# The attention sums of a graph network: one one-hot and one tile's values per engine

**Profile.** How to read it: one execution, slowest core, us unless ns; L and a number is a source line. 1 busy time by engine, 2 the same in 40 slices (tenths; PEclk the granted TensorE clock), 3 DMA queues, 4 the chain that set the end, 5 groups by cost and what they waited for, 6 DMA issues and landing times. The chain is left out here.

```text
span 3958.0 us, 59997 instructions
## 1 busy us (share of the span) xinstructions
PE 3069.0 (78%) x12431; PEld 2298.1 (58%) x12432; DVE 2119.6 (54%) x3964; ACT 1155.8 (29%) x2543; POOL 1129.8 (29%) x1245
## 2 busy tenths in 40 slices
PE   3755655653888869999997999999986777657979
PEld 2633333332555647777776777777775665544568
DVE  6355555556886254544423555555558864883231
ACT  1000000001886223333430000000009975653312
POOL 2155555551111010000003445445440002740023
PEclk9866676666999779999998999999998989988979
DMA  1577777774775010000003655555550000004134
GB/s 55 194 223 220 235 236 228 239 229 108 200 200 169 1 65 1 7 1 7 7 7 112 170 163 168 165 168 169 166 159 1 0 19 0 1 0 167 79 132 140
DMA packets 223965, 456.50 MB, mean 115 GB/s; under 512 B 30076, under 2 KB 113476, under 8 KB 222460
## 3 DMA queue, kind: packets, MB, share of 16 engines
q1 hardware_dynamic: 162814, 262.19, 21.5%
q0 software_dynamic: 61056, 193.06, 16.7%
HBM read 365.80 MB, written 90.33 MB: 115 GB/s over the span
## 5 line engine op out<-in xcount | busy, mean ns | idle before, releaser
L517 PE MATMUL bank<-scores_k,scores_hotT 128*128 x864 | 383.4, 589 | 305.0 <-DVE scores_hotT L547 181.1
L1643 PE MATMUL bank<-conv_w,conv_eT 128*128 128x256 f32 x2532 | 581.8, 379 | 0.0
L1591 POOL DMA_INDIRECT conv_h<-table_h,conv_ix x424 | 410.0, 967 | 415.1 <-ACT conv_ix L1580 318.5
L1643 PEld LDWEIGHTS bank<-conv_w,conv_eT 128*128 128x128 f32 x2532 | 482.0, 190 | 65.9
L517 PEld LDWEIGHTS bank<-scores_k,scores_hotT 128*128 128x128 f32 x864 | 224.3, 287 | 445.2 <-issue 413.8
L495 POOL DMA_INDIRECT x<-table_qv,scores_ix x324 | 306.4, 946 | 391.6 <-ACT scores_ix L485 291.2
L1387 ACT ACTIVATE area<-bank,nodes_bi,nodes_sc 128x320 f32<-128x320 f32 x320 | 197.5, 617 | 373.5 <-PE bank L1304 373.5
L1650 PE MATMUL bank<-conv_msg,conv_hot 128*128 128x256 f32 x848 | 228.5, 392 | 69.7 <-DVE conv_msg L1617 69.5
L906 PE MATMUL bank<-attend_pv,attend_hot 128*128 128x260 f32 x848 | 236.3, 403 | 56.6 <-POOL attend_pv L840 31.5
L1580 ACT ACTIVATE conv_ix<-src 128x2 int32 x212 | 43.2, 204 | 794.5 <-DVE conv_msg L1617 625.5
L1534 DVE SCALAR_TENSOR_TENSOR x<-bank,nodes_w,x 128x256 f32<-128x256 f32 x200 | 96.7, 484 | 320.0 <-PE bank L1313 320.0
(11 more groups left out here) (438 smaller groups left out, 5203.7 us busy)
## 6 DMA issues: line engine op xcount, KB each, us to landing
conv_eT<-in_edges SPq DMA_DIRECT2D x212, 384.0 KB
attend_v<-edge_v SPq DMA_DIRECT2D x212, 256.0 KB, 3.0
edge_v<-x SPq DMA_DIRECT2D x162, 256.0 KB
edge_v<-scores_qv SPq DMA_DIRECT2D x54, 256.0 KB
hidden_rows<-rows SPq DMA_DIRECT2D x25, 512.0 KB, 4.1
top_wd<-in_top_wd SPq DMA_DIRECT2D x8, 1024.0 KB, 12.2
conv_h<-table_h,conv_ix POOLq DMA_INDIRECT x424
x<-in_x SPq DMA_DIRECT2D x2, 3200.0 KB, 13.0
```

Of the source, the lines that this page charges most:

```text
L517: mm = nc.tensor.matmul(banks[u % UN][:, g * F:(g + 1) * F], hotT[:, u % UN, g * P:(g + 1) * P], k[:, bass.ds(t, 1), :].rearrange("p t f - ...
L1591: nc.gpsimd.indirect_dma_start(out=h[:, u, g, :], out_offset=None, in_=m.d_h, in_offset=bass.IndirectOffsetOnAxis(ap=ix[:, u * G + g:u * G ...
L1643: mm = nc.tensor.matmul(banks[u][:, g * F:(g + 1) * F], eT[:, u, g, c], w[:, c], start=c == 0, stop=c == EC - 1)
```

**Starting point.**

| | before |
|---|---|
| time, median of 3 runs | 3953.9 us (3950.02 to 3970.9) |
| the profiled execution's own time | 3959.73 us |
| its span in the profile | 3958.0 us |
| busy in 976 to 1260 us (the attention pass, 284 us) | PE 236.31, PEld 145.03, DVE 230.98, ACT 228.32, POOL 47.91 us |
| granted TensorE clock in that stretch | 0.98 |
| share of DMA in it | 0.71, 201 GB/s |

**Reference program.**

```python
def _L0_gnn_ref(feat, src, dst, Wq, bq, Wk, bk, Wv, bv, ...):
    q = (feat @ Wq.T + bq).reshape(n, H, D)          # n = 3125, H = 4, D = 64
    k = (feat @ Wk.T + bk).reshape(n, H, D)
    v = (feat @ Wv.T + bv).reshape(n, H, D)
    e = jnp.einsum('ehd,ehd->eh', q[src], k[dst]) * scale
    m = jax.ops.segment_max(e, dst, num_segments=n)
    ex = jnp.exp(e - m[dst])
    denom = jax.ops.segment_sum(ex, dst, num_segments=n)
    sa = ex / denom[dst]
    agg = jax.ops.segment_sum(sa[:, :, None] * v[src], dst, num_segments=n)
    rst = agg.reshape(n, H * D)
    ...
```

**Change tried.** The weigh of a step is split: VectorE multiplies the values of its first tile, GpSimd those of its second, behind its copy and behind the arrival of the values. The one-hots are split too: ScalarE makes that of the first tile (one distance and one relu, each 128x128), VectorE that of the second tile in one is-equal instruction (128x128), between its weigh and its keep. TensorE waits for two semaphores more at each step, SyncE for one more before it reloads a value buffer.

```diff
--- before.py
+++ after.py
@@ -771,11 +771,13 @@
         v = st.sb("v", [P, UN, G, F])
         pv = st.sb("pv", [P, UN, G, WIDE])
         minus = st.sb("minus", [P, ET])
-        far = st.sb("far", [P, UN, G * P])
+        far = st.sb("far", [P, UN, P])
         hot = st.sb("hot", [P, UN, G * P])
         weighted, multiplied, kept, hots, copied, own = (
             st.sem(x) for x in ("weighted", "multiplied", "kept", "hots", "copied", "own"))
         diff, exps, free, x_loaded = st.sem("diff"), st.sem("exps"), st.sem("free"), st.sem("x_loaded")
+        weighted_far, hots_far = st.sem("weighted_far"), st.sem("hots_far")
+        free_far = st.sem("free_far")
         arrived = [st.sem(f"arrived{u}") for u in range(UN)]
         with nc.Block() as block:
             @block.sync
@@ -785,6 +787,7 @@
                     for u in range(UN):
                         t, i = step_at(sp, m, r * UN + u)
                         sp.wait_ge(weighted, r * UN + (u + 1))
+                        sp.wait_ge(weighted_far, r * UN + (u + 1))
                         sp.sem_inc(free, 1)
                         sp.dma_start(v[:, u], m.d_v[u][:, bass.ds(i, G), :]).then_inc(arrived[u], 16)
                 sp.wait_ge(x_loaded, 16)
@@ -795,33 +798,30 @@
                 act.wait_ge(diff, 3)
                 nc.scalar.activation(m.probs[:], m.probs[:], ACT.Exp, scale=float(HD) ** -0.5).then_inc(exps, 1)
 
-                def distance(word, u, g):
+                def distance(word, u):
                     t, i = node_tile(act, word), edge_tile(act, word)
-                    nc.scalar.activation(far[:, u, g * P:(g + 1) * P], m.node_no[:, bass.ds(t * P, P)], ACT.Abs,
-                                         bias=minus[:, bass.ds(i + g, 1)]).then_inc(own, 1)
+                    nc.scalar.activation(far[:, u], m.node_no[:, bass.ds(t * P, P)], ACT.Abs,
+                                         bias=minus[:, bass.ds(i, 1)]).then_inc(own, 1)
 
                 def one_hot(r, u):
-                    act.wait_ge(own, r * (UN * G) + (G * u + G))
+                    act.wait_ge(own, r * UN + (u + 1))
                     act.wait_ge(multiplied, r * UN + (u + 1))
-                    nc.scalar.activation(hot[:, u], far[:, u], ACT.Relu, scale=-1.0, bias=1.0).then_inc(hots, 1)
+                    nc.scalar.activation(hot[:, u, 0:P], far[:, u], ACT.Relu, scale=-1.0, bias=1.0).then_inc(hots, 1)
 
                 def round_of(r, word, more):
 
                     for u in range(UN):
                         if more or u + 1 < UN:
                             act.wait_ge(hots, r * UN + (u + 2))
-                            distance(word, (u + 1) % UN, 0)
-                            later = word_at(act, m, r * UN + (u + 2)) if more or u + 2 < UN else word
-                            distance(word, (u + 1) % UN, 1)
-                            word = later
+                            distance(word, (u + 1) % UN)
+                            word = word_at(act, m, r * UN + (u + 2)) if more or u + 2 < UN else word
                         one_hot(r, u)
                     return word
                 last = last_round(act, m)
                 carried = act.alloc_register("attend_word")
                 word = word_at(act, m, 0)
-                distance(word, 0, 0)
+                distance(word, 0)
                 act.reg_mov(carried, word_at(act, m, 1))
-                distance(word, 0, 1)
                 with act.Fori(0, last) as r:
                     act.reg_mov(carried, round_of(r, act.snap(carried), True))
                 round_of(last, act.snap(carried), False)
@@ -830,6 +830,8 @@
             def _(pool):
                 pool.sem_inc(hots, UN)
                 pool.sem_inc(weighted, UN)
+                pool.sem_inc(weighted_far, UN)
+                pool.sem_inc(hots_far, UN)
                 pool.sem_inc(kept, UN)
                 pool.wait_ge(exps, 1)
                 with pool.Fori(0, rounds_of(pool, m)) as r:
@@ -838,6 +840,12 @@
                         t, i = step_at(pool, m, s)
                         pool.wait_ge(multiplied, s + 1)
                         nc.gpsimd.tensor_copy(pv[:, u, :, F:WIDE], m.probs[:, bass.ds(i, G), :]).then_inc(copied, 1)
+                        pool.wait_ge(arrived[u], r * 16 + 16)
+                        pool.sem_inc(free_far, 1)
+                        nc.gpsimd.tensor_tensor(pv[:, u, 1:2, 0:F].rearrange("p g (h d) -> p g h d", h=HEADS),
+                                                v[:, u, 1:2].rearrange("p g (h d) -> p g h d", h=HEADS),
+                                                m.probs[:, bass.ds(i + 1, 1), :].unsqueeze(3).to_broadcast([P, 1, HEADS, HD]),
+                                                ALU.mult).then_inc(weighted_far, 1)
 
             @block.vector
             def _(dve):
@@ -853,10 +861,12 @@
                     i = edge_tile(dve, word)
                     dve.wait_ge(arrived[u], r * 16 + 16)
                     dve.wait_ge(multiplied, r * UN + (u + 1))
-                    nc.vector.tensor_tensor(pv[:, u, :, 0:F].rearrange("p g (h d) -> p g h d", h=HEADS),
-                                            v[:, u].rearrange("p g (h d) -> p g h d", h=HEADS),
-                                            m.probs[:, bass.ds(i, G), :].unsqueeze(3).to_broadcast([P, G, HEADS, HD]),
+                    nc.vector.tensor_tensor(pv[:, u, 0:1, 0:F].rearrange("p g (h d) -> p g h d", h=HEADS),
+                                            v[:, u, 0:1].rearrange("p g (h d) -> p g h d", h=HEADS),
+                                            m.probs[:, bass.ds(i, 1), :].unsqueeze(3).to_broadcast([P, 1, HEADS, HD]),
                                             ALU.mult).then_inc(weighted, 1)
+                    nc.vector.tensor_scalar(hot[:, u, P:G * P], m.node_no[:, bass.ds(node_tile(dve, word) * P, P)], m.dst[:, bass.ds(i + 1, 1)], None,
+                                            ALU.is_equal).then_inc(hots_far, 1)
 
                 def keep(r, u, word):
                     t = node_tile(dve, word)
@@ -884,10 +894,12 @@
                     if k < 2:
                         i = edge_tile(dve, word)
                         dve.wait_ge(arrived[k], 16)
-                        nc.vector.tensor_tensor(pv[:, k, :, 0:F].rearrange("p g (h d) -> p g h d", h=HEADS),
-                                                v[:, k].rearrange("p g (h d) -> p g h d", h=HEADS),
-                                                m.probs[:, bass.ds(i, G), :].unsqueeze(3).to_broadcast([P, G, HEADS, HD]),
+                        nc.vector.tensor_tensor(pv[:, k, 0:1, 0:F].rearrange("p g (h d) -> p g h d", h=HEADS),
+                                                v[:, k, 0:1].rearrange("p g (h d) -> p g h d", h=HEADS),
+                                                m.probs[:, bass.ds(i, 1), :].unsqueeze(3).to_broadcast([P, 1, HEADS, HD]),
                                                 ALU.mult).then_inc(weighted, 1)
+                        nc.vector.tensor_scalar(hot[:, k, P:G * P], m.node_no[:, bass.ds(node_tile(dve, word) * P, P)], m.dst[:, bass.ds(i + 1, 1)],
+                                                None, ALU.is_equal).then_inc(hots_far, 1)
                 with dve.Fori(0, last) as r:
                     for x, word in zip(carried, round_of(r, [dve.snap(x) for x in carried], True)):
                         dve.reg_mov(x, word)
@@ -901,6 +913,8 @@
                         pe.wait_ge(hots, s + (1 + UN))
                         pe.wait_ge(copied, s + 1)
                         pe.wait_ge(weighted, s + (1 + UN))
+                        pe.wait_ge(weighted_far, s + (1 + UN))
+                        pe.wait_ge(hots_far, s + (1 + UN))
                         pe.wait_ge(kept, s + 1)
                         for g in range(G):
                             mm = nc.tensor.matmul(banks[u][:, 0:WIDE], hot[:, u, g * P:(g + 1) * P], pv[:, u, g],
```

**Predicted.** VectorE's work was taken to bound the attention pass, about 1.30 us a step, 277 us for 212 steps. VectorE's exchange gained nothing and GpSimd's exclusion added 42 us, giving 3996 us, range 3946 to 4040 us.

**Outcome.** Change in run time: +1.4%.

| | before | after |
|---|---|---|
| median, all runs | 3960.43 us (10 runs) | 4015.26 us (9 runs) |
| ratio to before | | 1.0136, 95% interval 1.0112 to 1.016 |
| span of the profiled execution | 3958.0 us | 4026.4 us |
| attention pass, first to last weight load | 982.9 to 1259.1 us, 276 us | 993.0 to 1322.9 us, 330 us |
| VectorE from one weigh to that of four steps later, median | 5.23 us | 6.26 us |

The kernel is slower by 1.4%, about 54 us, and the attention pass alone is 54 us longer. A round of four steps takes 1.03 us more, and 53 rounds make 55 us. The two profiled executions differ by 68 us; the 14 us outside the pass are within the 23 to 30 us over which the runs of one kernel spread.

What follows compares the result with a forecast made beforehand.

Steps and rivals of the forecast that it cites:

- a term whose removal gave nothing back: Attention pass: GpSimd's multiply and VectorE's SBUF work exclude one another, 14 to 65 us more, taken as 42 us.
- a term that was put at about nothing: VectorE's step: the halved weigh and the added is-equal cancel, -10 to +10 us over the pass.
- VectorE bounds the pass by its work, 0.69 us of weigh and 0.425 us of keep.: Attention pass: VectorE's weigh and keep make 1.12 us of a step, with nearly no wait for another engine.
- The one sign that the prediction had, 0.57 us of issue at the end of each round: VectorE in the attention pass: the rest of its time is 0.57 us of issue once in four steps.
- The weigh gives 0.27 us, the is-equal takes 0.286 us at most, so VectorE gains nothing: -10 to +10 us.: VectorE's step: work of 1.07 to 1.13 us after the change against 1.12 us before.
- GpSimd's multiply, 0.65 us, and VectorE's SBUF work follow one another: 14 to 65 us more, 42 us.: Attention pass: GpSimd stands still while VectorE multiplies from SBUF; only the keep overlaps, 1.37 to 1.6 us a step.
- What ScalarE saves was not on the path.: Attention pass: taking one-hot work off ScalarE was claimed to save no time; no size given.
- The other side: the engines share SBUF after all, VectorE needs 1.05 us a step, 3942 us.: Attention pass, strongest counter-case: shared SBUF and an is-equal of 0.2 us, kernel at about 3942 us, not slower; no own chance.

**Why the prediction was right in its outcome and wrong in its cause.**

The forecast was 3996 us with a range of 3946 to 4040 us, slower; the kernel took 4015 us, 1.4% more than before. The direction and the range held, the mechanism did not: the 42 us forecast came from a term whose removal gave nothing back, and the loss of 54 us came from a term that was put at about nothing.

**The main cause.** The pass is slower because VectorE's is-equal, the one-hot of the second tile, lengthens VectorE's instruction stream: it needs addresses worked out in registers from the step's word, and VectorE's sequencer, which reads the program, spends 0.13 and 0.045 us of each step on the two instructions that do it. VectorE waited for no other engine in the pass. The keep (the sum's add) starts 1.00 us after the weigh (the multiply of the values) in place of 0.77 us, and 1.20 us in place of 0.79 us in the first step of a round; a round of four steps takes 6.26 us in place of 5.23 us, and 53 rounds make 55 us. With the is-equal left in place but reading at fixed addresses, the kernel was at 1.0025 times the time before (1.0 to 1.0049), against 1.0136. With the is-equal as in the change, but VectorE's step words not loaded in the loop (0.31 us each), it was at 0.9949. The is-equal's arithmetic does not make the time: VectorE's busy time in the pass was 231.0 us before and 231.1 us after, and its idle time between instructions rose from 47 to 101 us.

**"VectorE bounds the pass by its work, 0.69 us of weigh and 0.425 us of keep."** The engine was right, the kind of bound was not. With only the values split and the weigh cut to about 0.43 us, the keep still started 0.77 us after the weigh and the round stayed at 5.23 us. VectorE's issue and its arithmetic happened to be of one length before, so the profile showed an engine with almost no gaps. It was not ScalarE that held the round: in that run its one-hots were ready 2.3 us or more before TensorE loaded them, and TensorE's load came 0.07 us behind VectorE's weigh. The one sign that the prediction had, 0.57 us of issue at the end of each round, it took for a fixed cost, and not for a sign that VectorE had no instruction ready.

**"The weigh gives 0.27 us, the is-equal takes 0.286 us at most, so VectorE gains nothing: -10 to +10 us."** This is the step that failed. The durations were right (0.426 and 0.280 us). The sum of durations was not the time of the step, as the prediction put the is-equal's address work at nothing: VectorE's busy time did stay, at 231 us, but its idle time in the pass went up by 54 us. The whole loss of 54 us belongs here. The change with the one-hots' split alone, where the weigh is 0.69 us and GpSimd multiplies nothing, was at 1.0123 (1.0087 to 1.016), with the same round of 6.26 us: the loss comes from one added instruction and its addresses.

**"GpSimd's multiply, 0.65 us, and VectorE's SBUF work follow one another: 14 to 65 us more, 42 us."** The size of the multiply was right, 0.63 us. That the engines exclude one another is real as well: an is-equal that met the multiply took up to 0.73 us and ended 0.08 us behind it, against 0.28 us alone, 18 us in all. But without GpSimd's multiply the kernel was at 1.0132 (1.0093 to 1.0171), no faster. The stretches lay in time in which VectorE would have been idle. That 42 us were forecast and 54 us came is luck: the two have no cause in common. This step mistook a delay of an instruction for a delay of the step.

By the Trainium skill, "SBUF — State Buffer", section "Who interferes with whom", a VectorE instruction with two SBUF inputs contends with a GpSimd instruction that reads SBUF; of a VectorE instruction in a two-port mode and GpSimd, the one that issues first has the shared ports for its whole length and the other is blocked fully. The rows agree that the second waits for the first, with 0.64 us for an is-equal of 0.28 us; and with VectorE's word loads gone the weigh went from 0.426 to 0.667 us, so the rule matters once issue no longer hides it.

**"What ScalarE saves was not on the path."** It held: before the change ScalarE's one-hots of a step were ready 2.8 to 3.6 us before TensorE loaded them, and taking 78 us of work off ScalarE (228 to 150 us busy) made nothing faster.

**"The other side: the engines share SBUF after all, VectorE needs 1.05 us a step, 3942 us."** Its condition came close to true in the run without GpSimd's multiply, where VectorE's instructions were not stretched: the arithmetic of a step was then some 1.05 us, 0.422, 0.280 and 0.425 less 0.08 us of overlap, and the round still took 6.26 us, 1.57 us a step.

What stays open: the two register instructions are 0.18 us of the 0.26 us that a step became longer on average, and how the rest divides between the issue of the is-equal and the pauses around it was not separated. How fast the pass would be with issue shortened in the kernel before was not run either; ScalarE, with 1.2 us of work a step there, may hold it then.

**What to carry to other kernels.**

In a loop whose addresses come from loaded words, count an engine's instruction stream beside its arithmetic: an instruction with its own register addresses cost 0.26 us a step here, and with fixed addresses 0.04 us, although its work is 0.28 us. Test an engine with no gaps by halving one of its instructions; if the next one starts as late as before and no other engine or transfer was late for it, the engine is bound by issue, and work moved off it buys nothing. The trace's control instructions, asked for by line, show what the stream consists of. A stretched instruction is a cost only where there was no idle time behind it to take it up.

**What the runs showed of the hardware.**

- VectorE's median interval from weigh to keep was 0.77 us for weighs of 0.69 and 0.43 us, and 1.00 us with the is-equal for both, to the hundredth. The word load (0.305 us) starts within 0.12 us of the start of the weigh in the kernel before, so it and the register work run while the weigh executes, and only what is longer shows as a gap. The Trainium skill, "Advanced Engine Details and Errata", section "Sequencer Loop", says that engine instructions are pushed into a queue and control instructions are executed by the sequencer itself; the constant intervals agree with that.
- Control instructions of VectorE in this kernel: 0.305 us to load a step's word into a register, 0.040 to 0.17 us for one of register arithmetic.
- The end of a round of the loop added 0.57 us of idle time ahead of the next weigh in the kernels before and after, whatever the weigh's length.
- VectorE was busy for 231 of the 276 us of the pass before the change, 84%, and its pace was still not set by that work. The Trainium skill, "Perfetto Trace Analysis", section "Identifying the Most-Contended Engine", takes occupancy on VectorE for a fair measure of how near it is to roofline, that is, to its peak; here the weigh was cut by 0.26 us and no median start-to-start interval moved, so in this loop with loaded addresses the measurement decides against reading 84% as nearness to the engine's limit in arithmetic.
- The trace put 37 us of idle time ahead of the keep down to TensorE's bank in the kernel after. They went with the word loads (1.7 us were left), and the matmuls in question had ended at least 0.8 us before each keep outside the first and last steps, so that name was not the cause.
- GpSimd and VectorE held each other up in both directions: GpSimd's copy took 0.33 us against a weigh in the kernel before, VectorE's is-equal 0.64 us against GpSimd's multiply in the kernel after. A stretched is-equal ended 0.08 us after the multiply, a stretched weigh 0.28 us after it.
